# Half of a down projection moved from beside the last scans to behind them, and two x tiles loaded into the H ring

### What does this kernel compute?

```python
# per core: x is 2048 x 1024; inner width 2048, 16 states per channel; FFN width 4096
def mixer(x):
    x_ssm, z = split(x @ W_in.T)
    B, C = x_ssm @ W_B.T, x_ssm @ W_C.T
    dt = softplus(x_ssm @ W_dt.T + b_dt)
    # for every channel d and state n, over t:
    #   h = exp(dt * A) * h + dt * B_t * x_t;   y_t = sum_n h * C_t
    y = (scan(x_ssm, A, B, C, dt) + x_ssm * D) * silu(z)
    return y @ W_out.T * sigmoid(output_gate)
def ffn(x):                     # act_quant: 8 bits per row; weight_quant: -1, 0, 1
    g, u = bitlinear(x, w_gate), bitlinear(x, w_up)
    return bitlinear(silu(g) * u, w_down)
x = x + mixer(layernorm(x))
x = x + ffn(layernorm(x))
```

### What does the change do?

The eight d = 1 parts of the third chunk's second down projection are no longer beside the scans of the fourth chunk. Four stand behind the last chunk's output projection, at `END + 20`, before the first transposes; four stand behind the first four transposes, before gate and up. The eight d = 0 parts are spread over the 28 slots that held sixteen. As the third chunk's x tiles now stay in `xt` until behind the scans, tiles 12 and 13 of the last chunk are loaded into the H ring (`H_t`), once every hc product that reads it is done.

```diff
@@ stage_parts
-                                    (214, 28, d_parts(p, 1)), (246, 9, o_parts(ch, 0)[:3])):
+                                    (214, 28, d_parts(p, 1)[:8]), (246, 9, o_parts(ch, 0)[:3])):
@@ last_parts
     out += [(END + 11 + i, q) for i, q in enumerate(o_parts(p, 1))]
+    held = d_parts(p - 1, 1)[8:]
+    out += [(END + 20 + i, q) for i, q in enumerate(held[:4])]
     out += [(END + 27 + i, q) for i, q in enumerate(iqt_parts(0) + iqt_parts(1))]
+    out += [(END + 31 + i / 8, q) for i, q in enumerate(held[4:])]
     gu = gu_parts(p, 0) + gu_parts(p, 1)
@@ the list of x loads
-    XT += [("o", 4 * _p + i, _t + i, 0) for i in range(2)]
     if _p == NCH - 1:
         break
+    XT += [("o", 4 * _p + i, _t + i, 0) for i in range(2)]
...
-                             ("o", 14, END + 2, 0), ("o", 15, END + 3, 0)]:
+                             ("o", 12, END + 2, 0), ("o", 13, END + 2, 0),
+                             ("o", 14, END + 3, 0), ("o", 15, END + 3, 0)]:
@@ x1_tile
         if tg >= 14:
             return blk(a_t, tg - 14, D)
-        return blk(xt, XUSE[kind if tg < 12 else "o", tg] % 2, D)
+        if tg >= 12:
+            return blk(H_t, tg - 12, D)
+        return blk(xt, XUSE[kind, tg] % 2, D)
@@ x_load
-            if kind == "o" and tg >= 14:
-                sp.wait_ge(s_scan, END)
+            if kind == "o" and tg >= 12:
+                sp.wait_ge(s_scan if tg >= 14 else s_hc, END)
                 sp.dma_start(out=x1_tile("o", tg), in_=x_in[rows, :]
-                             ).then_inc(s_x0[tg - 14], 16)
+                             ).then_inc(s_x0[tg - 12], 16)
@@ evict
-                    if d == 0 and kind == "o" and tg >= 14:
-                        ve.wait_ge(s_x0[tg - 14], 32)
+                    if d == 0 and kind == "o" and tg >= 12:
+                        ve.wait_ge(s_x0[tg - 12], 32 if tg < 14 else 16)
```

More of the change, by code:

```diff
@@ L676, in build_program @@
     s_wxst, s_x0, s_wdst, s_first = (
-        sems("wxst", 4), sems("x0l", 2), sem("wdst"), sems("first", 2))
+        sems("wxst", 4), sems("x0l", 4), sem("wdst"), sems("first", 2))
     s_all = sem("all_out")
@@ L1027, in cast @@
             if i == 0:
-                for s in s_xl + s_x0:
+                for s in s_xl + s_x0[0:2]:
                     gp.wait_ge(s, 16)
```

### What does the profiler show before the change?

The page is one execution under the profiler, slowest core; times in us unless marked ns, Lnnn a source line. Parts: engine busy times, 40 slices in busy tenths (PEclk is TensorE's granted clock), DMA queues, the critical chain, the costliest instruction groups (busy, mean ns, idle before and its releaser), DMA issues.

```text
span 2301.9 us, 34693 instructions; the slowest of 8 cores (2274.7 to 2301.9 us)
## 1 busy us (share of the span) xinstructions
PE 1858.5 (81%) x9115; PEld 899.7 (39%) x9270; DVE 1831.8 (80%) x1984; ACT 1519.0 (66%) x2529; POOL 1401.2 (61%) x1207
## 2 busy tenths in 40 slices
PE   6795666676578787778898998988978988986998
PEld 3342333332234343334444444444433444443444
DVE  2776877799798688899878999889889898885451
ACT  3677988787577887686456787884446767442640
POOL 1576777786666566467776677667766677781000
PEclk9797788787699899899999999999989999998999
DMA  9859999987899665967855537364665373755443
GB/s 170 211 120 239 221 253 219 248 221 205 284 297 276 187 208 180 259 217 170 262 188 186 156 110 188 124 166 140 207 203 144 110 192 102 195 189 167 153 137 122
DMA packets 295709, 438.91 MB, mean 191 GB/s; under 512 B 160992, under 2 KB 201312, under 8 KB 295520
## 3 DMA queue, kind: packets, MB, share of 16 engines
q1 hardware_dynamic: 288464, 415.58, 60.7%
q0 software_dynamic: 7056, 21.11, 6.3%
HBM read 374.23 MB, written 80.35 MB: 197 GB/s over the span
## 4 chain that ended last, share of the span: by engine, by line
PE 41%; DVE 20%; issue 10%; DMA 10%; ACT 9%; SPq 5%; DVEq 4%; POOL 1%; ACTq 0%; POOLq 0%
DVE H_t L1481 11%; PE ps L1641 10%; PE ps L1667 6%; PE ps L1585 5%; PE u_ps L1693 4%; PE y_ps L1678 4%; PE ps L1565 3%; ACT a_t L1121 3%; DMA xt<-x 3%; PE ps L1653 2%; PE u_ps L1641 2%; DMA pf<-w_u 2%; SPq L958 1%; PE u_ps L1667 1%; SPq L922 1%
## 5 line engine op out<-in xcount | busy, mean ns | idle before, releaser
L1077 POOL TENSOR_TENSOR hc<-H_t,Cb 128x512 bf16<-128x512 f32 x1024 | 1224.0, 1207 | 616.9 <-DVE H_t L1481 609.3
L1481 DVE TENSOR_TENSOR_SCAN H_t<-a_t,h_state,u_ps 128x512 f32<-128x512 f32 x1024 | 1253.8, 1264 | 104.1 <-PE u_ps L1693 77.5
L1121 ACT ACTIVATE a_t<-dtb,A_all 128x512 f32<-128x512 bf16 x1024 | 680.0, 713 | 165.3 <-DVE H_t L1481 164.9
L1693 PE MATMUL u_ps<-diag,wT 128*128 128x256 bf16 x2048 | 332.6, 288 | 209.6 <-DVE H_t L1481 205.8
L1641 PE MATMUL ps<-wF,xqF 128*128 128x512 fp8e4 x1736 | 423.2, 391 | 57.8 <-ACT gu L1196 47.1
L1678 PE MATMUL y_ps<-hc,ident 128*128 128x512 bf16 x934 | 304.6, 402 | 82.5 <-POOL hc L1077 68.6
L1693 PEld LDWEIGHTS u_ps<-diag,wT 128*128 128x128 bf16 x2048 | 199.9, 102 | 394.3 <-issue 296.2
L1641 PEld LDWEIGHTS ps<-wF,xqF 128*128 128x128 bf16 x1736 | 170.3, 100 | 256.2 <-issue 89.8
L1565 PE MATMUL ps<-xs,wF 128*128 128x512 bf16 x1003 | 250.6, 393 | 4.9 <-ACT szev L1190 2.5
L1115 ACT COPY h_state<-H_t 128x2 f32<-128x2 f32 x384 | 71.8, 187 | 220.8 <-DVE H_t L1481 219.1
L1667 PE MATMUL ps<-wF,q2F 128*128 128x512 fp8e4 x768 | 181.7, 384 | 2.5 <-ACT wT L1173 1.5
(11 more groups left out here) (149 smaller groups left out, 1789.5 us busy)
## 6 DMA issues: line engine op xcount, KB each, us to landing
wF<-wq_s SPq DMA_DIRECT2D x192, 512.0 KB, 3.9
pf<-w_g SPq DMA_DIRECT2D x64, 512.0 KB, 9.2
pf<-w_u SPq DMA_DIRECT2D x64, 512.0 KB, 9.9
wF<-wout_s SPq DMA_DIRECT2D x64, 512.0 KB, 5.1
wF<-wdt_s SPq DMA_DIRECT2D x62, 512.0 KB, 5.8
pf<-w_d SPq DMA_DIRECT2D x44, 512.0 KB, 5.5
wI<-win_s SPq DMA_DIRECT2D x72, 256.0 KB, 5.5
xt<-x SPq DMA_DIRECT2D x28, 512.0 KB, 7.5
```

Of the source, the lines that this page charges most:

```text
L1077: gp.tensor_tensor(blk(hc, t % RC), blk(H_t, t % RH), blk(Cb, t % N), ALU.mult).then_inc(s_hc, 1)
L1121: sc.activation(blk(a_t, tau % RA), blk(dtb, k % 3), ACTF.Exp, scale=A_all[:, tau % SL:tau % SL + 1]).then_inc(s_exp, 1)
L1481: ve.tensor_tensor_scan(blk(H_t, tau % RH), blk(a_t, tau % RA), u_tile(tau), h_state[:, at:at + 1], ALU.mult, ALU.add).then_inc(s_scan, 1)
L1693: m = te.matmul(u_ps[:, at:at + 256], blk(wT[k % 3], b, 128), diag[:, dg:dg + 256], start=True, stop=True)
```

### What were the times without the change?

| | |
|---|---|
| time, median of 3 (range) | 2307.01 us (2302.16 to 2402.81) |
| the profiled execution's own time | 2303.65 us |
| its span, slowest core (4) | 2301.9 us |
| spans of the cores | 2274.7 to 2301.9 us |
| busy: TensorE matmul, VectorE, ScalarE, GpSimd | 81%, 80%, 66%, 61% |
| chain that ended last: TensorE, VectorE, issue, DMA, ScalarE | 41%, 20%, 10%, 10%, 9% |
| mean granted TensorE clock, core 4 | 0.922 |

### What was predicted before the run?

VectorE and TensorE share the limit in the last scans; behind them TensorE's output projection, VectorE's layernorm chain, then TensorE. -5.5 + 0.2 - 1 + 1 = -5.3 us from about 2304.5 gives 2299 us, range 2291 to 2308 us.

### What happened to the run time?

The edit hardly moved the run time (-0.42%).

The changed kernel takes 2301.72 us, the kernel before 2309.98 us (medians of 22 runs each). The ratio is 0.9958, 95% interval 0.9942 to 0.9975, so it is 0.42% or about 9.7 us faster. Medians over all runs contain disturbed ones; the ratio is of undisturbed runs, whose medians are 2308.9 and 2299.6 us. The profiled execution took 2293.62 us, span 2291.9 us on core 0.

What follows compares the result with a forecast made beforehand.

Steps and rivals of the forecast that it cites:

- the scans: Last scans, beside the second down projection: matmuls and two evictions leaving would save 5.5 us of at most 8.2 us.
- cap: Last scans: at most 8.2 us can go, 6.8 us of VectorE idle time plus 1.4 us of two evictions.
- the lump at 2036: A spot at 2036 in the last scans, expected to stay, so 5.5 us was counted instead of 8.2 us.
- hiccups: Irregularities at the handover in the last scans, expected to stay; no size of their own was given.
- Filling the two waits behind the scans: Behind the scans, four parts (6.9 us) go into each TensorE gap; 0.1 to 0.3 us is paid, summed as +0.2.
- The clock got back: Gate and up's first 16 matmuls took 4.90 us instead of 3.45; filled gaps return about 1 us.
- The x tiles: Behind the last hc, x tiles are asked for late and load with the weights: 1 us more on the chain.

### Why was the prediction right in its sum and wrong in its largest term?

The forecast was 2299 us, 5.3 us faster than before; the change measured a ratio of 0.9958 (0.9942 to 0.9975), about 9.7 us faster, 2301.72 us. The time lay in the range, the direction was right, and the size was little more than half of the measured one. That 2299 us came so close to the time itself is luck: the start it was counted from, 2304.5 us, was 4.4 us below the 2308.9 us that the kernel before takes in the median, and the gain was forecast 4.4 us too small.

- **Main cause: TensorE's matmuls between the scans' inputs.** Per pair of scans TensorE makes the scans' inputs (`u_ps`) and then ran one or two parts of the down projection, of 8 matmuls each, before the next. The change took 64 matmuls (13.8 us) out of the last 41 scans, and these fell from 61.86 to 53.27 us, mean of the cores. With the same number of matmuls left out in place in the old kernel, loads and evictions kept, they fell to 55.30 us and the kernel measured a ratio of 0.9967 (0.9951 to 0.9983). VectorE's idle time there, mean of the cores, went from 7.71 to 1.93 us without those matmuls and to 0.52 us in the changed kernel. Of the 8.6 us, 7.2 us is that idle time and 1.4 us VectorE's own work, as two evictions left.
- **Not DMA traffic.** With the x tiles' loads alone moved out of the scans they took 62.12 us, no less than before, and leaving matmuls out in place gained with all weight loads still there.
- **The term that was mis-sized: the scans, forecast -5.5 us, measured -8.6 us.** I had worked out a cap of 6.8 us of idle VectorE plus 1.4 us of evictions, 8.2 us, and then took a third off because "the lump at 2036" (from 2042 to 2048 VectorE was idle 3.2 of 6 us) and hiccups would stay. They did not. Behind the lump stood down parts: two pairs in a row with two down parts each, 4.62 and 3.62 us of matmuls, behind which the scans waited 1.94 and 1.87 us. In the changed kernel VectorE was busy 52.33 of 52.69 us on the profiled core. The cap was the better forecast, and I had the row of what ended those waits (`u_ps`) before me. It was still a little low, as core 4, from which it was read, is among the cores with the least idle time (6.78 us; mean 7.71 us).
- **Filling the two waits behind the scans: forecast +0.2 us, measured none.** The stretch from the first output eviction to gate and up is 31.60 us before and 31.59 us after on the profiled cores, with 13.4 us more of TensorE work in it, so that work is not on the chain that sets it: VectorE's layernorm, with ScalarE. The parts are followed by waits of 1.00 and 0.34 us, so they fit, the second closely.
- **The clock got back: forecast -1 us, measured -1.65 us.** After a wait of 6.86 us the first 16 matmuls of gate and up took 4.92 us; with the waits filled, 3.27 us at a granted clock of 1.00. With three quarters of the fill left out they took 4.96 us again. In the records, matmuls of 512 columns follow each other at 0.43 us at the low level (1.2 GHz) and 0.22 us at the high one (2.4 GHz). The Trainium skill, page "TensorE: Matmul & The Clock Gate", section "Wait — 56ns, not 53.3ns?", gives start-to-start times of 426.7 and 215.7 ns for matmuls of that size back to back; the trace agrees.
- **The x tiles: forecast +1 us by late x tiles, measured +0.6 us by other ways.** From the last scan to gate and up the changed kernel takes 43.63 us, the kernel before 43.00 us. The first output eviction waited for TensorE, not for x, and came 0.45 us later in the mean after the last scan. What the records show there is the clock: TensorE began the output projection at the low level. On core 0 it had only two sums `y_ps` to form between 2062.1 and 2066.3, waited 1.26 and 1.63 us before them, and the granted clock was 0.59 from 2064 to 2068:

```profile
2066.77 0.63 PE L1659 MATMUL u_ps<-wF,ybr 128*128 128x512 bf16 x1
2067.20 0.63 PE L1659 MATMUL ps<-wF,ybr 128*128 128x512 bf16 x1
...
2072.15 0.38 PE L1659 MATMUL u_ps<-wF,ybr 128*128 128x512 bf16 x1
2072.37 0.38 PE L1659 MATMUL ps<-wF,ybr 128*128 128x512 bf16 x1
...
2076.16 1.41 DVE L1405 SCALAR_TENSOR_TENSOR H_t<-ps,gcol,H_t 128x512 f32<-128x512 f32 x2 [8.69 <-PE ps L1659]
```

  The first two start 0.43 us apart, the next two 0.22 us. In the old kernel half of the cores already began so (12.06 us from last scan to eviction) and half at full clock (10.8 us); in the changed one seven of eight take 11.7 us or more. This part is read from the traces; no run held the clock up there, and why it is low there is open. That TensorE had less to do is not enough: with the remaining eight parts kept in the first 14 slots it had still less beside the last 23 scans, and seven of eight cores began at full clock.

  With the x tiles moved alone, gate and up started 1.06 us later in the mean, the size that I forecast, but not by late x tiles: on three cores TensorE waited 1.5 to 2.0 us for an output-projection weight tile. They are the three that began that projection at full clock and asked for the tile soonest behind the x loads; the five that began at the low level did not wait. So the slow start on seven of its eight cores goes with the small loss of the changed kernel, 0.2 us in the mean (0.20 and 0.56 us of waits on two cores). That is read from the traces, and its eighth core, at full clock, did not wait either, which stays open.
- **The sum:** -8.6 us in the scans, +0.45 to the first eviction, +0.2 to gate and up, -1.65 by the clock, +0.2 in the rest make -9.4 us, against 9.7 us timed.

The spread of the eight remaining parts over all 28 slots, which I had counted with the relief, is worth 1.2 us in the scans: with them kept in the first 14 slots the last 41 scans took 54.44 us. As the output projection then started faster, only 0.4 us of that was left at the end, and the kernel measured a ratio of 0.9968 (0.9951 to 0.9984).

### What carries over to other kernels?

Where two engines feed each other in pairs, look for the pair with two fillers as well as at the average: here two double parts held 3.8 of 6.8 us of the bottleneck's idle time on one core, though a third held none. When the trace says that the idle time ends on the engine that is relieved, take nearly all of it as the gain; here 7.2 of 7.7 us came. A filler put into a wait for another engine's chain costs nothing while it ends before that chain does, and it pays by keeping TensorE's clock up (3.45 us instead of 5.11 us for the 16 matmuls behind it). Look at more than one core before pricing the clock: from the last scan to the first output eviction the profiled core was among the fastest before the change (10.81 us) and the slowest after it (13.41 us).

### What of the hardware was not expected

Over the last 41 scans TensorE's busy time fell from 55.4 to 41.9 us, mean of the cores, and its granted clock stayed where it was, 0.94. What moved is the place of the dips: from tau 982 to 1000 the clock went from 0.96 to 1.00, from tau 1000 to the last scan from 0.92 to 0.89, and from there to the first output eviction from 0.93 to 0.86.

A low clock cost nothing where VectorE set the pace: with the remaining parts not spread, one core ran the last 27.6 us before the last scan at 0.72 while VectorE was busy 27.60 of 27.60 us. It did cost where a filler stood between two pairs: with the down parts halved in place, 8 matmuls took 3.62 us on five cores and 2.84 to 2.98 us on three, and the last 41 scans took 56.1 us on the five and 53.9 us on the three.
